# Graph attention with residual and layer norm: rows normalised and sums weighed on GpSimd, ten comparisons a pass on VectorE

**Trace summary.** The page is one execution under the profiler, slowest core; times in us unless marked ns, Lnnn a source line. Parts: engine busy times, 40 slices in busy tenths (PEclk is TensorE's granted clock), DMA queues, the critical chain, the costliest instruction groups (busy, mean ns, idle before and its releaser), DMA issues.

```text
span 2033.7 us, 74695 instructions
## 1 busy us (share of the span) xinstructions
PE 1968.4 (97%) x33296; PEld 1944.3 (96%) x33296; DVE 1963.5 (97%) x2070; ACT 1948.6 (96%) x1954; POOL 190.3 (9%) x180
## 2 busy tenths in 40 slices
PE   7768999999999999999999999999999999999997
PEld 5668999999999999999999999999999999999997
DVE  3999999999999999999999999999999999999888
ACT  4897999999999999999999999999999999999996
POOL 0200000000100001000010001010010001001000
PEclk9989999999999999999999999999999999999999
DMA  9999999888989887889898988989897898854221
GB/s 350 358 356 372 309 276 262 258 222 238 270 234 260 269 262 237 238 254 287 236 262 235 277 242 239 267 231 297 234 263 232 257 263 263 234 148 127 86 55 43
DMA packets 289934, 498.59 MB, mean 245 GB/s; under 512 B 133008, under 2 KB 142224, under 8 KB 289616
## 3 DMA queue, kind: packets, MB, share of 16 engines
q1 hardware_dynamic: 285408, 477.96, 79.0%
q0 software_dynamic: 4080, 15.73, 2.2%
q10 hardware_dynamic: 128, 0.13, 0.0%
HBM read 438.83 MB, written 25.56 MB: 228 GB/s over the span
## 4 chain that ended last, share of the span: by engine, by line
ACT 67%; PE 19%; DVE 7%; issue 4%; DMA 3%; SPq 0%; POOL 0%; DVEq 0%; ACTq 0%; POOLq 0%
ACT big L573 64%; PE acc L1094 19%; DMA raw<-in_adj_dram 2%; DVE big L786 1%; DVE big L807 1%; ACT big L625 1%; DVE big L813 1%; DVE AT L781 1%; ACT big L631 1%; DMA v_parts<-big 1%; DMA AT<-in_x_dram 0%; DVE nat L714 0%; PE acc L1024 0%; SPq L386 0%; PE acc L1135 0%
## 5 line engine op out<-in xcount | busy, mean ns | idle before, releaser
L1094 PE MATMUL acc<-big 128*128 128x130 f16 x32448 | 1854.3, 220 | 17.1 <-DVE big L813 11.0
L1094 PEld LDWEIGHTS acc<-big 128*128 128x128 fp8e4 x32448 | 1849.3, 98 | 21.9 <-issue 21.9
L573 ACT ACTIVATE big<-big,d_all 128x1024 int8<-128x1024 f32 x1720 | 1821.4, 1222 | 14.3 <-PE acc L1094 14.3
L807 DVE SCALAR_TENSOR_TENSOR big<-big,AT 128x1024 uint32<-128x1024 uint32 x508 | 616.4, 1214 | 19.2 <-ACT big L573 17.2
L813 DVE SCALAR_TENSOR_TENSOR big<-AT,big 128x1024 uint32<-128x1024 uint32 x508 | 617.5, 1216 | 2.7 <-DVE big L807 0.5
L724 DVE TENSOR_SCALAR big<-raw 128x4096 uint8<-128x4096 int32 x112 | 256.1, 2287 | 0.0
L793 DVE TENSOR_SCALAR big<-big,d_all 128x1024 uint8<-128x1024 f32 x312 | 228.3, 744 | 0.0
L517 POOL TENSOR_TENSOR wden<-big,ab 128x16 f32<-128x16 f32 x31 | 73.1, 2358 | 821.2 <-DVE big L835 810.9
L1054 PE MATMUL acc<-big 128*128 128x256 f32 x256 | 60.6, 392 | 16.6 <-DVE AT L781 16.6
L731 DVE SCALAR_TENSOR_TENSOR big<-big 128x512 uint32<-128x512 uint32 x112 | 76.3, 681 | 0.0
L1054 PEld LDWEIGHTS acc<-big 128*128 128x128 f32 x256 | 48.6, 194 | 27.0 <-DVE AT L781 20.6
(11 more groups left out here) (73 smaller groups left out, 383.7 us busy)
## 6 DMA issues: line engine op xcount, KB each, us to landing
raw<-in_adj_dram SPq DMA_DIRECT2D x252, 1024.0 KB, 8.5
big<-v_parts SPq DMA_DIRECT2D x512, 260.0 KB, 7.8
v_parts<-big SPq DMA_DIRECT2D x16, 1040.0 KB, 8.4
big<-s_rows SPq DMA_DIRECT2D x32, 512.0 KB, 7.2
AT<-in_x_dram SPq DMA_DIRECT2D x16, 512.0 KB, 8.8
big<-in_x_dram POOLq DMA_DIRECT2D x8, 1024.0 KB, 9.8
out_dram<-big POOLq DMA_DIRECT2D x7, 1024.0 KB, 12.0
AT<-in_adj_dram SPq DMA_DIRECT2D x4, 1024.0 KB, 14.5
```

The lines of the kernel that those rows point to most:

```text
L573: return nc.scalar.activation(signs(0 if first else 1, h, g)[:, :, b, :], rows0 if first and h == 0 else sq[:, h % 2], ACT.Sign, bias=dfla ...
L807: nc.vector.scalar_tensor_tensor(out=w, in0=w, scalar=EDGE[g % 2], in1=edges(c, g), op0=ALU.bitwise_and, op1=ALU.bitwise_and).then_inc(pos ...
L1094: return nc.tensor.matmul(acc[:, k, o:o + 2 * VO], m[:, t // 2, b, t % 2 * P:(t % 2 + 1) * P], Vr[:, v:v + 2 * VO], start=opens, stop=Fals ...
```

**Starting point.**

| | before |
|---|---|
| time, median of 3 runs | 2035.49 us (2035.22 to 2035.89) |
| profiled execution, its own time | 2035.59 us |
| its span | 2033.7 us |
| TensorE busy, matmul | 1968.4 us (97%) |
| VectorE busy | 1963.5 us (97%) |
| ScalarE busy | 1948.6 us (96%) |
| GpSimd busy | 190.3 us (9%) |
| mean granted TensorE clock | 0.993 of full |
| chain that ended last, by engine | ScalarE 67%, TensorE 19%, VectorE 7% |
| the costliest line of that chain | the signs, L573, 64% |

**Reference program.**

```python
def gat(x, W, a, adj):                    # x 8192x256, W 4x256x64, adj 8192x8192 int32
    xt = einsum('ni,hio->hno', x, W)
    src = einsum('hnf,hf->hn', xt, a[:, :64])
    dst = einsum('hnf,hf->hn', xt, a[:, 64:])
    e = leaky_relu(src[:, :, None] + dst[:, None, :], 0.2)
    e = where(adj > 0, e, -inf)
    att = softmax(e, axis=2)
    return einsum('hij,hjf->hif', att, xt).transpose(1, 0, 2).reshape(n, 256)

x = layernorm(x + gat(x, W, a, adj))      # over the 256 features of a row
```

**Patch.**

`normalise` moves from ScalarE to GpSimd for all chunks but the last, and is called after `deviation` in the chunk that follows, four rows of tiles before and four behind the third `shares` of that chunk (all eight at once in the last chunk). The weighing of the sums moves from VectorE, step 8, to the end of `shares` on GpSimd. In steps 7 and 11 of a pass ScalarE now leaves one block to VectorE for every head; before, it did so in step 11 only for heads 0 and 3, and VectorE compared ten blocks a pass for these and nine for heads 1 and 2.

```diff
--- before.py
+++ after.py
@@ -328,7 +328,7 @@
         def scalar_blocks(g, h, first=False, last=False):
             if first:
                 return B if h == 0 or g % 4 < 3 else B - 2
-            return B - g % 2 - (g in (7, 11)[:1 + (h % 3 == 0)]) if not last else B if g == 0 else B - 1
+            return B - g % 2 - (g in (7, 11)) if not last else B if g == 0 else B - 1
 
 
 
@@ -346,13 +346,6 @@
             if last:
                 return [2 * (s - 12), 2 * (s - 12) + 1] if 12 <= s < NG else []
             steps = (13, 15, NG + 3, NG + 5, NG + 13, NG + 15, 2 * NG + 3, 2 * NG + 5)
-            return [steps.index(s)] if s in steps else []
-
-        def normalised_at(s, last):
-            if last:
-                steps = (NG + 8, NG + 13, 2 * NG + 3, 2 * NG + 8, 2 * NG + 13, 3 * NG + 3, 3 * NG + 8, 3 * NG + 13)
-            else:
-                steps = (3 * NG + 3, 3 * NG + 7, 3 * NG + 11, 3 * NG + 15, 4 * NG + 3, 4 * NG + 7, 4 * NG + 11, 4 * NG + 15)
             return [steps.index(s)] if s in steps else []
 
         def sums4():
@@ -497,6 +490,12 @@
                 pool.wait_ge(shift_done, 2 * c + 1)
                 nc.gpsimd.tensor_tensor(out=shift[:, :], in0=shift[:, :], in1=rstd[:, :], op=ALU.mult).then_inc(shift_done, 1)
 
+            def normalise(c, ts):
+                pool.wait_ge(shift_done, 2 * c + 2)
+                for t in ts:
+                    nc.gpsimd.tensor_scalar(y[c % 2][:, t, :], y[c % 2][:, t, :], rstd[:, t:t + 1], shift[:, t:t + 1],
+                                            ALU.mult, ALU.add).then_inc(norm_done, 1)
+
             def store(c, n):
                 pool.wait_ge(norm_done, T * c + T)
                 pool.dma_start(out_v[c], y[n]).then_inc(out_done, 16)
@@ -520,6 +519,10 @@
                 pool.wait_ge(rden_done, p + 1)
                 nc.gpsimd.tensor_tensor(out=share[:, :, :], in0=w, in1=rden[:, :].unsqueeze(2).broadcast_to([P, T, 2]),
                                         op=ALU.mult).then_inc(share_done, 1)
+                pool.wait_ge(share_done, p + 1)
+                u4 = sums4()[:, :, :, 0:O]
+                nc.gpsimd.tensor_tensor(out=u4, in0=u4, in1=share[:, :, :].unsqueeze(3).broadcast_to([P, T, 2, O]),
+                                        op=ALU.mult).then_inc(wu_done, 1)
 
             for c in range(NC):
                 if c:
@@ -532,10 +535,14 @@
                 shares(c * H)
                 if c == NC - 1:
                     deviation(c - 1)
+                    normalise(c - 1, range(T))
                 shares(c * H + 1)
                 if 0 < c < NC - 1:
                     deviation(c - 1)
+                    normalise(c - 1, range(T // 2))
                 shares(c * H + 2)
+                if 0 < c < NC - 1:
+                    normalise(c - 1, range(T // 2, T))
             store(NC - 2, (NC - 2) % 2)
             for part in range(3):
                 r = ROWS_OF_PART[part]
@@ -623,13 +630,6 @@
                 if part == 0:
                     act.wait_ge(added, p + 1)
                 nc.scalar.activation(u_part(part), acc_part(p, part, 1), ACT.Copy, scale=1.0 / LOW).then_inc(low_done, 1)
-
-            def normalise(c, n, ts):
-                if ts:
-                    act.wait_ge(shift_done, 2 * c + 2)
-                for t in ts:
-                    nc.scalar.activation(y[n][:, t, :], y[n][:, t, :], ACT.Identity, bias=shift[:, t:t + 1],
-                                         scale=rstd[:, t:t + 1]).then_inc(norm_done, 1)
 
             def chunk(c, n, first=False, second=False, last=False):
                 for h in range(H):
@@ -653,10 +653,6 @@
                                 ins.then_inc(sgn_done, 1)
                             if g == 2 and b < 3 and not (first and h == 0):
                                 low(p - 1, b)
-                        if not first and not second:
-                            normalise(c - 2, n, normalised_at(H * NG + h * NG + g, False))
-                        if not first:
-                            normalise(c - 1, 1 - n, normalised_at(h * NG + g, last))
 
             chunk(0, 0, first=True)
             chunk(1, 1, second=True)
@@ -838,13 +834,6 @@
                 dve.wait_ge(den_done, p + 1)
                 nc.vector.reciprocal(rden[:, :], den[:, :]).then_inc(rden_done, 1)
 
-            def weigh(p):
-
-                dve.wait_ge(share_done, p + 1)
-                u4 = sums4()[:, :, :, 0:O]
-                nc.vector.tensor_tensor(out=u4, in0=u4, in1=share[:, :, :].unsqueeze(3).broadcast_to([P, T, 2, O]),
-                                        op=ALU.mult).then_inc(wu_done, 1)
-
             def add_pos(p, ec, eh, n):
 
                 dve.wait_ge(res_in[n], 8 * (ec - n) + 16)
@@ -929,8 +918,6 @@
                                 high(p, 2)
                             if g == 5:
                                 inverse(p)
-                            if g == 8:
-                                weigh(p)
                             if g == 12:
                                 add_neg(p, eh, 1 - n01 if h == 0 else n01)
                         if not ended and early is merges:
```

**Predicted.** VectorE, halted by GpSimd, was to bound the kernel: 9.6 us of halts less 3.4 us of work per chunk, part absorbed by 1 us of slack, about 31 us over six chunks. Forecast 2062 us, range 2021 to 2092.

**After the run.** Run time went up by 1.2%.

| | before | after |
|---|---|---|
| time, median (lowest to highest) | 2035.69 us (2035.22 to 2035.96) | 2059.42 us (2059.14 to 2059.77) |
| profiled execution, its own time | 2035.59 us | 2059.57 us |
| its span | 2033.7 us | 2057.5 us |
| VectorE busy | 1963.5 us | 1992.9 us |
| ScalarE busy | 1948.6 us | 1919.0 us |

The change makes the kernel 1.2% slower: the ratio is 1.0116, with a 95% interval of 1.0103 to 1.0130. Runs of either kernel differ by under 1 us among themselves, the two kernels by 23.7 us.

A forecast was written before the change was run, and what follows sets the result against it.

The forecast's parts named there:

- The mechanism: GpSimd and VectorE: while a long GpSimd operation runs, VectorE, almost all two-SBUF-operand work, is halted; slower by over 0.2%: chance 0.60.
- the main term: VectorE in chunks 1 to 6: four weighings on GpSimd halt it for 1.6 us each per chunk.
- two smaller terms: VectorE: eight normalised rows a chunk hold it 0.4 us each; the first chunk has slack, so loses nothing.
- TensorE has only some 9 us to give back, and without side effects the time ends near 2026 us.: TensorE, chunks 1 to 6: 0.4 ns to give back on each of 1,024 matmuls a pass, 24 passes; floor near 2026 us.
- GpSimd and VectorE exclude each other both ways.: Shared SBUF port pair: each long GpSimd operation halts VectorE, as VectorE's two-operand operations were seen to keep GpSimd out.
- Almost all of VectorE's work is of the kind with two SBUF operands, and so is held.: VectorE: almost all its work has two SBUF operands, so each long GpSimd operation halts it; no share given.
- A weighing holds VectorE for 1.6 us.: Weighing on GpSimd: 1,024 elements at an estimated 1.6 ns each halt VectorE for 1.6 us.
- its upper bound of 3.2 us: Weighing on GpSimd: up to 3.2 us of hold on VectorE if its two operands are read in turn.
- A normalised row holds it for 0.4 us.: Normalisation on GpSimd: a row of 256 elements at 1.6 ns each halts VectorE for 0.4 us, eight a chunk.
- VectorE's own work falls by 3.4 us a chunk.: VectorE, per chunk: loses four weighings, 4.9 us, and gains two comparisons, 1.5 us, so 3.4 us less work.
- Net of slack the chunks 1 to 6 lose some 5 us each, 31 us in all; the first and last chunk have slack.: Per chunk: 9.6 us halted less 3.4 us work, 6.2 us more, 1 us slack taking part; six chunks about 31 us.
- The way to the other side: GpSimd only fills VectorE's gaps.: GpSimd beside VectorE: never delays it, deadlines have about 25 us of room, time 2026 us; faster by over 0.2%: chance 0.33.

**Why the prediction was right.**

The main cause of the slowdown from 2035.7 to 2059.4 us is that each weighing of 1,024 sums on GpSimd halts VectorE for 1.64 us, where VectorE needs 1.13 us from one start to the next to do it itself, while VectorE was already full (idle for 2.1 us of a steady stretch of 550, so 0.9 us a chunk of 235 us). A kernel with a second such product per pass on GpSimd, and nothing more on any other engine, took 2106.5 us, 47.1 us more. With the weighing alone put back on VectorE it took 2045.9 us, 13.5 us less. With the weighing on neither engine it took 2026.5 us, 33 us less. The rest of the loss is two more comparisons a chunk on VectorE (without them 2050.8 us, 8.7 us less) and the holds by the normalised rows (with them back on ScalarE 2054.2 us, 5.2 us less).

The prediction's terms added up to some 2066 us, it named 2062, and 2059.4 was measured. The mechanism and the main term were right, two smaller terms were not, and they partly made up for each other.

Point by point:

- *TensorE has only some 9 us to give back, and without side effects the time ends near 2026 us.* With the weighing left out on both engines the kernel took 2026.5 us, with TensorE busy for all of a steady stretch of 550 us at 56.9 ns a matmul.
- *GpSimd and VectorE exclude each other both ways.* Before the result only one direction had a row. After it, a pair of comparisons took 3.05 us beside a weighing and 1.41 us before; a mask operation took 2.92 us against 1.21. The Trainium skill, "SBUF — State Buffer", states this in the section "SBUF: two separate sides" (the prediction named another section of the page), as an exclusive lock that whichever starts first holds for the whole instruction, between a GpSimd operation and a VectorE operation that has two SBUF inputs (then only if the GpSimd operation reads SBUF) or runs in a two-port mode. The traces agree on the exclusion in both directions: a weighing that started under a mask operation ended 1.76 us after it, and the comparison behind them was longer by 1.64 us. The row of the weighing is 1.9 to 2.8 us long, so how much of an instruction the lock covers can't be read from it.
- *Almost all of VectorE's work is of the kind with two SBUF operands, and so is held.* Misread. A quarter of its time before, 484 of 1963.5 us, went to operations on one tile (228.3 us of comparisons, 256.1 of conversions). They are held as well: 26 of the 31 weighings fell on a comparison, which reads one tile and one number per partition. In which mode it runs no run here shows. The price of a weighing is nearly the same on either kind (1.64 and, in four of five cases, 1.66 to 1.71 us), so the sum didn't suffer.
- *A weighing holds VectorE for 1.6 us.* Measured 1.64 us. The estimate came from a select of another kind on 128 elements less a fill of one, 1.6 ns an element, and didn't count the second operand, so that it fits so closely is partly luck; its upper bound of 3.2 us would have given some 2105 us (four times 1.6 us more in each of six chunks, on top of 2066).
- *A normalised row holds it for 0.4 us.* This step failed: the term was about three times too large. VectorE operations beside rows took 0.10 to 0.23 us longer, 6.7 us over 48 rows or 0.14 us a row, and moving all 56 rows changed the time by 5.2 us, 0.09 us a row. The 1.6 ns an element that fit the weighing don't fit a row of 256, where 0.14 us is 0.5 ns an element. Why is open, as the two differ in the kind of operation and in size at once.
- *VectorE's own work falls by 3.4 us a chunk.* From start to start it is 4 x 1.13 - 2 x 0.66 = 3.2 us. Close.
- *Net of slack the chunks 1 to 6 lose some 5 us each, 31 us in all; the first and last chunk have slack.* They lost 3.4 us each, 20.3 in all: GpSimd's first product of a pass stands 2.8 us later than before at the start of chunk 1 (387.96 against 385.18 us) and 23.1 us later at the end of chunk 6 (1815.80 against 1792.70). The overshoot comes from the rows. With what was measured the sum for a chunk is 4 x 1.64 + 8 x 0.14 - 3.2 - 0.9 = 3.6 us. The first chunk had less slack than was said, as 2.8 us were lost before chunk 1. From the end of chunk 6 on the difference grows only from 23.1 to 23.8 us, so the last chunk did have slack.
- *The way to the other side: GpSimd only fills VectorE's gaps.* Refuted by the doubled product, which cost 47.1 us; if GpSimd only filled gaps, that run would have shown no change.

The three parts, each undone alone, add up to 13.5 + 5.2 + 8.7 = 27.4 us, more than the 23.7 us of the whole. With only the normalisation moved, ScalarE was 21.8 us less busy and the kernel took 2038.2 us, 0.1% more than before. So putting the rows back when the other two are undone is worth only 2.5 us, and not 5.2. That ScalarE, without a gap in the kernel before, then sets the limit would explain it, but no run shows that apart.

Not settled in full is why a row costs the whole kernel 0.09 us. Single VectorE operations are longer by up to 0.23 us, but only 38 are for 48 rows, which brings the loss down to 6.7 us. The kernel regained 5.2 us of it with the rows back on ScalarE, where VectorE was then idle for 0.5 us of 550.

**What to carry to other kernels.**

Before work is moved to GpSimd beside a full VectorE, price it by how long it would halt VectorE, and not by GpSimd's free time: here GpSimd was 9% busy and still no spare engine for a product over SBUF. By these numbers such a move pays where the hold (1.64 us here) is shorter than VectorE's own time for the work (1.13 us here, so it wasn't), or where VectorE has slack, as in the last chunk, which lost under 1 us. Where three engines are full within 1% of one another, as here, relief of the one that the chain names is worth little (21.8 us less work on ScalarE gained nothing), so read all of them in the steady stretch first.

**What the runs showed of the hardware that was not expected.**

- The length of the hold is easy to read from the VectorE operation beside it, and hard from GpSimd's own: the weighing's own entry in the trace says 1.9 to 2.8 us, that of four normalised rows 7.7 to 13.9 us, of which VectorE lost 1.64 us and a few tenths. With the weighing back on VectorE a normalised row even took 3399 ns on the mean and not 2686, while the kernel was 13.5 us faster.
- Two products in a row held VectorE for 2 x 1.64 us. The second came in after one further VectorE operation, in most passes between the two comparisons of a pair (4.70 us and not 1.41) or between a comparison and the mask operation behind it (2.92 us and not 1.21).
